# Mamba layer with an FP4 feed-forward: D x added by VectorE, rings of three for convolved x and C groups, dt through DRAM in 16-byte pieces

## Chip, cores and metric

One core of a Trainium2 chip. The metric is the device time of one execution in microseconds; lower is better. The times of the kernel before are the median, lowest and highest of three runs.

## What is computed

Input x has shape 4 x 1024 x 128. A Mamba layer with 256 inner channels, 16 states and a causal convolution of 4 taps comes first, then a feed-forward of width 352 whose activations and weights are rounded to FP4 in blocks of 16. All arithmetic is float32.

```python
def _forward(x, ...):
    xz = x @ in_proj_w.T + in_proj_b
    x_main, z = split(xz)
    xc = silu(conv(x_main) + conv_b)            # causal, depthwise, 4 taps
    ssm = xc @ x_proj_w.T + x_proj_b            # B (16), C (16), one column for delta
    delta = softplus(ssm[..., -1:])
    A = -exp(A_log)
    def step(h, ts):
        h = exp(A * dt) * h + dt * B_t * x_t
        y = einsum('bdn,bn->bd', h, C_t) + D * x_t
        return h, y
    y = scan(step) * silu(z)
    r = y @ out_proj_w.T + out_proj_b + x
    return layernorm(r) * gamma + beta
x = layernorm(x + mamba(x))
x = layernorm(x + ffn_fp4(x))
```

## The kernel before

The four sequences of 1024 tokens are cut into eight halves of 512 tokens. Inner channels lie on partitions in two blocks m = 0, 1 of 128. The program is a pipeline of steps s = 1 to 11. In step s the half f = s is prepared (projection to B, C and delta, transposes to tokens), `early` = s+1 is convolved, g = s-1 runs through the state scan, e = s-2 goes through gate, output projection and the first norms, e2 = s-3 and e3 = s-4 through the feed-forward. Each engine has its own instruction stream, written out by hand: a step has 32 slots u (two for each state n: one for each channel block m), and in each slot an engine issues its fixed share. Engines meet through semaphores alone, and each engine works in order.

The core of a slot is: TensorE builds dt B x for one state and one block in PSUM (`place_dbx`, L1140), VectorE scans it with dA (`scan`, L861), and `place_dbx` of the next state waits for that scan, as there is one PSUM bank per block. ScalarE computes dA = exp(A dt) three states ahead (`exp_dA`, L611) from `dt_rep`, dt repeated over the partitions. GpSimd multiplies the states by C (`times_C`, L445, four `hc` buffers), and TensorE sums them over states in PSUM by transposes (`sum_states`, L1163) some five slots later; `times_C` waits for the sum four states back. The sums of one half start at u=11 of its step and end at u=4 of the next.

y of a half lives in `y_ps` (two banks). Its first writer is `start_y` (L1147 to L1157) at u=9 and u=10: eight products of `xc` with the diagonal matrix `D_diag`, which TensorE sums into the same banks. It waits for `gated`, the gates of the half before. Those follow at u=4 to 7 of the next step: ScalarE drains `y_ps` (`drain_y`), TensorE transposes it back (`turn_y`, L1171, u=6), VectorE multiplies by silu(z) (`gate`, L873, two instructions at u=7), TensorE projects (`out_proj`, L1193, u=11 and 12).

The preparation of half f goes TensorE `ssm_by_channel` (L1105, u=8), ScalarE `drain_rows` (L577, u=9), TensorE `ssm_by_token` (L1112, u=10), ScalarE silu of z and of the feed-forward's gate (L571, L656, u=10), then `drain_ssm` (u=11) with the first part of softplus; TensorE transposes `xc` to tokens in two pairs (`x_by_token`, L1124, u=12 and 14) through the one bank `f_ps`, ScalarE drains each (`drain_x_tok`, L598, u=13 and 15), and `x_transposed` for the half after (L1051, u=15) takes the bank again. GpSimd ends softplus before state 8 and writes `dt_tok`.

SyncE issues all DMAs, in order, each behind its waits. `store_C` writes C of a half to DRAM and `load_C(f, q)` repeats one group of four states over all partitions (1 MB); `C_rep` holds all four groups, so a group waits for the same group of the half before. `spread_dt` writes `dt_tok` (token p + 128 c on partition p, column c) to DRAM in token order, 4 bytes at a time, waits, and reads it back repeated over the partitions. `load_x_epi`, `load_x_front` and `store` move x and the result. Half 0's `dt_rep` is made on chip: TensorE multiplies a diagonal and VectorE copies it out of PSUM (L805).

Of the kernel before, what the change touches and what calls it, by code (L numbers as in the profile page):

```python
# [25 lines left out]
def mamba_fp4_ffn_kernel(  # L26
# [45 lines left out]
    SEL_RING = 2  # L72

# [3 lines left out]
    with ExitStack() as ctx:  # L77
# [25 lines left out]
        D_diag = sb("D_diag", [P, BLKS, P])  # L103
# [6 lines left out]
        xc = sb("xc", [P, 2, BLKS, HALF])  # L110
# [13 lines left out]
        C_rep = sb("C_rep", [P, N, HALF])  # L124
# [67 lines left out]
        C_loaded = [sem(f"C_loaded{q}") for q in range(GROUPS)]  # L192
# [78 lines left out]
        SET_XPROJ, SET_Z, SET_DVE = 18, 19, 23  # L271
# [20 lines left out]
        def _(sp):  # L292
# [16 lines left out]
            def load_C(f, q):  # L309
                if q == 0:  # L310
                    sp.wait_ge(C_stored, 16 * (f + 1))
                if f > 0:
                    sp.wait_ge(hc_ready, N * (f - 1) + GROUP * (q + 1))
                sp.dma_start(C_rep[:, GROUP * q:GROUP * (q + 1), :].rearrange("p n t -> p (n t)"),
                             C_dram[f:f + 1, GROUP * q * HALF:GROUP * (q + 1) * HALF].partition_broadcast(P))\
                    .then_inc(C_loaded[q], 16)
# [66 lines left out]
        def _(pool):  # L383
# [54 lines left out]
            def times_C(j):  # L438
                g, n = j // N, j % N
                if n % GROUP == 0:  # L440
                    pool.wait_ge(C_loaded[n // GROUP], 16 * (g + 1))
                if j >= HC_RING:
# [4 lines left out]
                                C_rep[:, n:n + 1, :].broadcast_to([P, BLKS, HALF]), ALU.mult).then_inc(hc_ready, 1)  # L447
# [83 lines left out]
        def _(act):  # L531
# [14 lines left out]
            def silu_conv_at_once(f):  # L546

                for m in range(BLKS):
                    act.wait_ge(conv_filled, BLKS * f + m + 1)
                    A.activation(xc[:, f % 2, m, :], r_ps if m else f_ps[:, :], ACT.Silu, bias=conv_bias[:, m:m + 1])\  # L550
# [829 lines left out]
```

## Time and profile before

| | us |
|---|---|
| median of three runs | 673.23 |
| lowest, highest | 671.87, 676.22 |
| the profiled execution | 670.96 |
| its span in the profile | 669.2 |

| engine | busy us | share of the span |
|---|---|---|
| TensorE (PE) | 603.3 | 90% |
| its weight loads (PEld) | 502.2 | 75% |
| GpSimd (POOL) | 487.1 | 73% |
| VectorE (DVE) | 471.4 | 70% |
| ScalarE (ACT) | 384.5 | 57% |

TensorE's granted clock is at its higher level through nearly the whole span. A float32 product appears in the profile as two matmul records, so eight products are sixteen. "Chain" means the work that ended last, followed back from the end; its pieces in order of time have a start and a length. In timelines a bracket gives the idle time of the engine before the instruction and what ended it.

### The profile page before, as it was taken

The numbers are of one execution on the slowest core, as the hardware profiler recorded it, in microseconds if no ns is written. First come the engines' busy times: TensorE is split into PE (matmuls) and PEld (weight loads), VectorE is DVE, ScalarE is ACT, GpSimd is POOL, SyncE is SP. The second block draws the span as 40 slices with busy tenths as digits, with TensorE's granted clock in tenths as the row PEclk, the third lists the DMA queues.
The fourth block names the chain that finished last, engine by engine and source line by source line (L and its number), as shares of the span: only waits on it lengthen the run. The fifth ranks groups of instructions, "written<-read, shape, count | busy, mean of one in ns | idle before, by whom it ended". The sixth has DMA issues, their size and how long they took to land.

```text
span 669.2 us, 10999 instructions
## 1 busy us (share of the span) xinstructions
PE 603.3 (90%) x4270; PEld 502.2 (75%) x4270; DVE 471.4 (70%) x703; ACT 384.5 (57%) x645; POOL 487.1 (73%) x356
## 2 busy tenths in 40 slices
PE   6899999999999999999999999999988898892614
PEld 3468887978798888888797979888888788771403
DVE  3488878677669855996589766985599569936431
ACT  2666465846494749475775758484846382424332
POOL 1266878687769976997689886997699879954322
PEclk9799999999999999999999999999999999997767
DMA  3611311221122211421033202121032100000000
GB/s 91 241 44 67 95 65 64 97 80 64 64 79 82 80 64 31 146 80 64 17 97 104 94 24 82 64 79 64 27 134 80 64 17 17 1 1 16 0 16 16
DMA packets 24530, 43.65 MB, mean 65 GB/s; under 512 B 5554, under 2 KB 19358, under 8 KB 20382
## 3 DMA queue, kind: packets, MB, share of 16 engines
q1 hardware_dynamic: 24478, 42.96, 18.8%
q8 instruction: 33, 0.54, 0.4%
q14 instruction: 19, 0.16, 0.1%
HBM read 40.58 MB, written 2.37 MB: 64 GB/s over the span
## 4 chain that ended last, share of the span: by engine, by line
PE 76%; POOL 9%; DVE 7%; issue 4%; ACT 2%; DMA 0%; SPq 0%; POOLq 0%; ACTq 0%; DVEq 0%
PE dbx_ps L1140 29%; PE y_ps L1163 13%; PE f_ps L1059 7%; PE gr_ps L1212 6%; POOL hc L445 4%; PE f_ps L1242 3%; DVE hs L861 2%; PE y_ps L1156 2%; POOL ff_h L485 2%; PE f_ps L1105 2%; PE gr_ps L1225 2%; PE gr_ps L1193 2%; PE f_ps L1094 1%; PE gr_ps L1180 1%; PE y_ps L1171 1%
## 5 line engine op out<-in xcount | busy, mean ns | idle before, releaser
L445 POOL TENSOR_TENSOR hc<-hs,C_rep 128x1024 f32<-128x1024 f32 x128 | 303.4, 2372 | 93.9 <-DVE hs L861 55.6
L1140 PEld LDWEIGHTS dbx_ps<-sel_B,x_tok 128*128 128x128 f32 x2048 | 255.3, 192 | 62.6 <-issue 35.4
L1140 PE MATMUL dbx_ps<-sel_B,x_tok 128*128 128x128 f32 x2048 | 276.0, 278 | 10.2 <-DVE hs L861 9.8
L861 DVE TENSOR_TENSOR_SCAN hs<-dA,h_last,dbx_ps 128x512 f32<-128x512 f32 x128 | 163.0, 1276 | 64.4 <-PE dbx_ps L1140 61.7
L861 DVE TENSOR_TENSOR_SCAN hs<-dA,dbx_ps 128x512 f32<-128x512 f32 x128 | 155.4, 1216 | 63.2 <-PE dbx_ps L1140 59.7
L611 ACT ACTIVATE dA<-dt_rep,A_neg 128x512 f32<-128x512 f32 x256 | 172.3, 715 | 44.3 <-DVE hs L861 27.6
L1163 PE MATMUL y_ps<-ident,hc 128*128 128x128 f32 x1024 | 146.0, 273 | 0.2 <-POOL hc L445 0.2
L1163 PEld LDWEIGHTS y_ps<-ident,hc 128*128 128x128 f32 x1024 | 118.6, 141 | 2.1 <-issue 1.2
L434 POOL TENSOR_SCALAR_AFFINE_SELECT sel_B<-Bdt_tok 128x2048 f32<-128x2048 f32 x32 | 65.2, 2038 | 0.1
L1059 PE MATMUL f_ps<-xT,conv_wT 128*128 128x512 f32 x112 | 58.4, 608 | 0.0
L651 ACT ACTIVATE ff_q<-gr_ps 128x352 f32<-128x352 f32 x32 | 14.8, 464 | 66.4 <-PE gr_ps L1212 66.1
L1212 PE MATMUL gr_ps<-ffn_wT,x1qT 128*128 128x352 f32 x128 | 43.7, 464 | 2.8 <-ACT ff_h L652 2.7
L1225 PE MATMUL gr_ps<-ident,ff_q 128*128 128x128 f32 (+1 forms) x96 | 15.9, 311 | 32.8 <-POOL ff_q L495 32.8
L1225 PEld LDWEIGHTS gr_ps<-ident,ff_q 128*128 128x128 f32 (+1 forms) x96 | 12.3, 154 | 34.6 <-issue 17.8
L485 POOL TENSOR_TENSOR ff_h<-ff_h,ff_q 128x704 f32<-128x704 f32 x16 | 26.8, 1678 | 10.9 <-ACT ff_h L656 10.9
L1212 PEld LDWEIGHTS gr_ps<-ffn_wT,x1qT 128*128 128x128 f32 x128 | 21.8, 190 | 12.3 <-ACT ff_h L652 5.6
L660 ACT ACTIVATE gr_ps<-ff_n_hqT 128x1408 f32<-128x1408 f32 x8 | 10.8, 1348 | 31.1 <-DVE ff_n_hqT L960 31.1
L611 ACT ACT_TABLE_LOAD x22 | 28.2, 1283 | 0.4
L495 POOL TENSOR_TENSOR ff_q<-ff_q,scale_h 128x704 f32<-128x704 f32 x16 | 22.1, 1389 | 7.0 <-DVE ff_q L972 6.4
L1242 PE MATMUL f_ps<-down_wT,ff_n_hqT 128*128 128x128 f32 (+1 forms) x192 | 23.7, 274 | 0.0
L946 DVE TENSOR_REDUCE amax_h<-ff_h 128x44 f32<-128x704 f32 x16 | 13.9, 867 | 13.7 <-POOL ff_h L485 13.7
L1242 PEld LDWEIGHTS f_ps<-down_wT,ff_n_hqT 128*128 128x128 f32 (+1 forms) x192 | 22.6, 191 | 0.7 <-ACT ff_n_hqT L665 0.5
(175 smaller groups left out, 666.3 us busy)
## 6 DMA issues: line engine op xcount, KB each, us to landing
C_rep<-C_dram SPq DMA_DIRECT2D x32, 1024.0 KB, 4.6
x_front<-in_L_attn_x_dram SPq DMA_DIRECT2D x8, 256.0 KB, 2.8
x_epi<-in_L_attn_x_dram SPq DMA_DIRECT2D x8, 256.0 KB, 2.9
out_dram<-out_sb SPq DMA_DIRECT2D x8, 256.0 KB, 2.3
dt_rep<-dt_dram SPq DMA_DIRECT2D x7, 256.0 KB, 4.8
hs<-in_L_attn_in_proj_w_dram SPq DMA_DIRECT2D x1, 256.0 KB, 2.8
C_dram<-ssm_rows SPq DMA_DIRECT2D x8, 32.0 KB, 2.6
ff_h<-in_L_ffn_w_down_dram SPq DMA_DIRECT2D x1, 176.0 KB, 2.3
```

The costliest lines, as they stand in the source:

```text
L434: G.affine_select(out=sel_B[:, turn % SEL_RING, :, :], in_=b.unsqueeze(2).broadcast_to([P, GROUP * CH, P]), compare_op=ALU.is_equal, fill= ...
L445: G.tensor_tensor(hc[:, j % HC_RING, :, :], hs[:, j % H_RING, :].rearrange("p (m t) -> p m t", m=BLKS), C_rep[:, n:n + 1, :].broadcast_to( ...
L485: G.tensor_tensor(v, v, ff_q[:, 2 * i:2 * i + 2, :], ALU.mult).then_inc(hidden_ready, 1)
L495: G.tensor_tensor(q, q, to_blocks(scale_h[:, 2 * QF * i:2 * QF * (i + 1)]), ALU.mult).then_inc(hq_ready, 1)
L611: A.activation(dA[:, j % DA_RING, m, :], dt_rep[:, g % 2, :], ACT.Exp, scale=A_neg[:, m, n:n + 1]).then_inc(dA_ready, 1)
L861: V.tensor_tensor_scan(h, dA[:, j % DA_RING, m, :], dbx_ps[:, m, :], first, ALU.mult, ALU.add)\
L1059: T.matmul(conv_bank(f, m), conv_wT[:, m, tap, :], xT[:, at:at + HALF], start=(tap == 0), stop=False, skip_group_check=True)
L1140: last = T.matmul(dbx_ps[:, m, c * P:(c + 1) * P], x_tok[:, g % 2, c, m * P:(m + 1) * P], sel_B[:, j // GROUP % SEL_RING, n % GROUP * CH + ...
L1163: last = T.matmul(y_slice(c, m), hc[:, j % HC_RING, m, c * P:(c + 1) * P], ident[:, :], is_transpose=True, start=False, stop=(j % N == N - ...
L1212: last = T.matmul(g_ps[:, n, 0:FF], x1qT[:, c * P:(c + 1) * P], ffn_wT[:, n * FF:(n + 1) * FF], start=True, stop=True)
L1225: last = T.transpose(g_ps[0:w, c % 2, i * P:(i + 1) * P], ff_q[:, c, i * P:i * P + w], ident[:, :])
L1242: last = T.matmul(f_ps[:, c * P:(c + 1) * P], hqT[0:w, c, j * P:(j + 1) * P], down_wT[0:w, j, :], start=False, stop=(j == FC - 1), skip_gr ...
```

## The change

D x is no longer summed by TensorE. `start_y` and `D_diag` are gone; the first `sum_states` of a half starts the banks. VectorE adds D x to `y_ps` after the transposes back, in two new instructions (`skip_x`) at u=7, and the gates move to u=8. As `skip_x` reads `xc` two steps after it was written, `xc` becomes a ring of three. `C_rep` becomes a ring of three groups instead of four, so a load waits for the group three before it, and SyncE's order of a step is rewritten. `dt_tok` is written to DRAM as it lies, four columns of a partition together (16 bytes), in an own function ahead of a C load; `dt_rep` then holds the tokens in another order, which `exp_dA` undoes in the way it reads it (a step of four elements), and half 0's copy writes it in the same order.

```diff
+    C_RING = 3
+    XC_RING = 3
-        D_diag = sb("D_diag", [P, BLKS, P])
-        xc = sb("xc", [P, 2, BLKS, HALF])
+        xc = sb("xc", [P, XC_RING, BLKS, HALF])
-        C_rep = sb("C_rep", [P, N, HALF])
+        C_rep = sb("C_rep", [P, C_RING * GROUP, HALF])
...
             def load_C(f, q):
                 if q == 0:
                     sp.wait_ge(C_stored, 16 * (f + 1))
-                if f > 0:
-                    sp.wait_ge(hc_ready, N * (f - 1) + GROUP * (q + 1))
+                turn = GROUPS * f + q
+                at = GROUP * (turn % C_RING)
+                if turn >= C_RING:
+                    sp.wait_ge(hc_ready, GROUP * (turn - C_RING + 1))
...
+            def store_dt(f):
+                sp.wait_ge(dt_chain, 4 * (f + 1))
+                sp.dma_start(dt_dram[f:f + 1, :].rearrange("a (p c) -> p (a c)", p=P), dt_tok[:, :]).then_inc(dt_stored, 16)
             def spread_dt(f):
-                sp.wait_ge(dt_chain, 4 * (f + 1))
-                sp.dma_start(dt_dram[f:f + 1, :].rearrange("a (c p) -> p (a c)", p=P), dt_tok[:, :],
-                             allow_slow_non_contiguous=True).then_inc(dt_stored, 16)
                 sp.wait_ge(dt_stored, 16 * f)
...
             for s in range(1, STEPS):
-                if g is not None:
-                    load_C(g, GROUPS - 1)
+                if g is not None and g > 0:
+                    load_C(g, 2)
                 if e3 is not None:
                     store(e3)
+                if g is not None:
+                    load_C(g, 3)
+                if f is not None:
+                    store_C(f)
                 if e is not None and e + 1 < HALVES:
                     load_x_epi(e + 1)
-                if f is not None:
-                    store_C(f)
-                    load_C(f, 0)
                 if early is not None and early + 1 < HALVES:
                     sp.wait_ge(xT_filled, early + 1)
                     load_x_front(early + 1)
                 if f is not None:
+                    store_dt(f)
+                    load_C(f, 0)
+                    spread_dt(f)
                     load_C(f, 1)
-                    spread_dt(f)
-                    load_C(f, 2)
...
             def exp_dA(j, m):
-                A.activation(dA[:, j % DA_RING, m, :], dt_rep[:, g % 2, :], ACT.Exp,
+                A.activation(dA[:, j % DA_RING, m, :].rearrange("p (c t) -> p c t", c=CH), dt_rep[:, g % 2, :].rearrange("p (t c) -> p c t", c=CH), ACT.Exp,
                              scale=A_neg[:, m, n:n + 1]).then_inc(dA_ready, 1)
...
-            for n in range(BLKS):
-                put(V.tensor_scalar(D_diag[:, n, :], ident[:, :], columns[:, 6 + n:7 + n], None, ALU.mult))
...
-            V.tensor_copy(dt_rep[:, 0, :], y_ps[:, 1, :]).then_inc(dt_spread, 1)
+            V.tensor_copy(dt_rep[:, 0, :].rearrange("p (t c) -> p c t", c=CH),
+                          y_ps[:, 1, :].rearrange("p (c t) -> p c t", c=CH)).then_inc(dt_spread, 1)
...
+            def skip_x(e, m):
+                if m == 0:
+                    dve.wait_ge(y_turned, e + 1)
+                link(V.scalar_tensor_tensor(y_ps[:, m, :], xc[:, e % XC_RING, m, :], columns[:, 6 + m:7 + m], y_ps[:, m, :],
+                                            ALU.mult, ALU.add))
             def gate(e, m):
                 if m == 0:
-                    dve.wait_ge(y_turned, e + 1)
+                    linked()
                     dve.wait_ge(z_ready, e + 1)
...
                     if e is not None and u == 7:
+                        skip_x(e, 0)
+                        skip_x(e, 1)
+                    if e is not None and u == 8:
                         gate(e, 0)
                         gate(e, 1)
...
-            def start_y(g, b):
...
-                        T.matmul(y_slice(c, m), xc[:, g % 2, m, c * P:(c + 1) * P], D_diag[:, m, :],
-                                 start=(c == 2 * b and m == 0), stop=False, skip_group_check=True)
             def sum_states(j, b):
+                g, n = j // N, j % N
+                if n == 0:
+                    if g > 0:
+                        pe.wait_ge(gated, BLKS * g)
+                    else:
+                        pe.wait_ge(dt_spread, 1)
+                        pe.wait_ge(set_dve, SET_DVE)
                 pe.wait_ge(hc_ready, j + 1)
...
-                                        is_transpose=True, start=False, stop=(j % N == N - 1), skip_group_check=True)
+                                        is_transpose=True, start=(n == 0 and c == 2 * b and m == 0),
+                                        stop=(n == N - 1), skip_group_check=True)
...
-                    if g is not None and u in (9, 10):
-                        start_y(g, u - 9)
```

Left out: `times_C` follows the ring's index and semaphore, and every other place that names `xc` takes the index modulo 3.

## Rows read from the trace of the kernel before

**Rows 1.** The page, part 1: busy us, share of the span, instructions.

```profile
PE 603.3 (90%) x4270; PEld 502.2 (75%) x4270; DVE 471.4 (70%) x703; ACT 384.5 (57%) x645; POOL 487.1 (73%) x356
```

**Rows 2.** Busy time, step 5: length, PE, PEld, DVE, ACT, POOL, granted clock, DMA.

```profile
317.10:389.70 72.60, 72.60 (x531) 61.67 (x532) 54.02 (x81) 48.47 (x84) 60.14 (x44) 1.00 0.22 74
```

**Rows 3.** Chain in order of time, step 5: start us, length us, what.

```profile
327.40 1.83 PE f_ps L1105 x4
...
330.32 0.89 PE y_ps L1156 x8
...
332.11 0.89 PE y_ps L1156 x8
...
333.36 1.09 PE dbx_ps L1140 x8
...
342.85 0.44 PE f_ps L1124 x4
...
345.05 0.44 PE f_ps L1051 x4
```

**Rows 4.** Timeline of ACT, step 5: start us, busy us, line, operation, idle before.

```profile
329.27 0.68 ACT L577 ACTIVATE ssm_rows<-f_ps,ssm_bias 33x512 f32<-33x512 f32 x1 [1.01 <-PE f_ps L1105]
...
331.98 1.06 ACT L571 ACTIVATE gate_z<-gate_z 128x1024 f32<-128x1024 f32 x1
332.94 1.36 ACT L656 ACTIVATE ff_h<-ff_h 128x1408 f32<-128x1408 f32 x1
...
341.15 0.57 ACT L598 ACTIVATE x_tok<-f_ps 128x512 f32<-128x512 f32 x1
341.63 1.32 ACT L611 ACTIVATE dA<-dt_rep,A_neg 128x512 f32<-128x512 f32 x2
...
365.72 0.72 ACT L611 ACTIVATE dA<-dt_rep,A_neg 128x512 f32<-128x512 f32 x1 [1.43 <-DMA dt_rep<-dt_dram]
```

**Rows 5.** Timeline of DVE, step 5, the gates and scans 8 and 9.

```profile
326.56 1.26 DVE L878 TENSOR_TENSOR gate_z<-y_ps,gate_z 128x512 f32<-128x512 f32 x2
327.74 1.21 DVE L861 TENSOR_TENSOR_SCAN hs<-dA,dbx_ps 128x512 f32<-128x512 f32 x1
330.43 1.22 DVE L861 TENSOR_TENSOR_SCAN hs<-dA,dbx_ps 128x512 f32<-128x512 f32 x1 [1.48 <-PE dbx_ps L1140]
```

**Rows 6.** Timeline of DVE in steps 1, 2, 8 and 9.

```profile
53.73 1.21 DVE L861 TENSOR_TENSOR_SCAN hs<-dA,dbx_ps 128x512 f32<-128x512 f32 x1
...
114.36 1.27 DVE L861 TENSOR_TENSOR_SCAN hs<-dA,h_last,dbx_ps 128x512 f32<-128x512 f32 x1
...
544.70 2.44 DVE L861 TENSOR_TENSOR_SCAN hs<-dA,h_last,dbx_ps 128x512 f32<-128x512 f32 x2
...
609.60 0.89 DVE L946 TENSOR_REDUCE amax_h<-ff_h 128x44 f32<-128x704 f32 x1 [2.03 <-POOL ff_h L485]
```

**Rows 7.** Chain in order of time, steps 1, 2, 7 and 8.

```profile
55.75 0.89 PE dbx_ps L1140 x8
...
118.77 1.09 PE dbx_ps L1140 x8
...
481.66 2.28 issue
...
524.35 0.66 PE gr_ps L1201 x4
...
548.08 0.89 PE dbx_ps L1140 x8
```

**Rows 8.** Line L627 of ACT: count, ns minimum/median/maximum, first and last start.

```profile
L627 ACT ACTIVATE h_last<-hs x16: 198/202/219, 50.3 to 521.0; 128x8 f32<-128x8 f32 x16
```

**Rows 9.** DMA issues: count, KB each, median us to landing.

```profile
C_rep<-C_dram SPq DMA_DIRECT2D x32, 1024.0 KB, 4.6
...
C_dram<-ssm_rows SPq DMA_DIRECT2D x8, 32.0 KB, 2.6
...
dt_dram<-dt_tok SPq DMA_DIRECT2D x7, 2.0 KB, 9.0
```

More of the change, by code:

```diff
@@ L191, in mamba_fp4_ffn_kernel @@
         C_stored = sem("C_stored")
-        C_loaded = [sem(f"C_loaded{q}") for q in range(GROUPS)]
+        C_loaded = [sem(f"C_loaded{q}") for q in range(C_RING)]
         stored = sem("stored")
@@ L270, in mamba_fp4_ffn_kernel @@
         SET_CONV_ROWS, SET_CONV_W, SET_COLUMNS, SET_TAPS, SET_BIAS, SET_CONV_W1, SET_TAP_T = 1, 10, 11, 13, 15, 16, 17
-        SET_XPROJ, SET_Z, SET_DVE = 18, 19, 23
+        SET_XPROJ, SET_Z, SET_DVE = 18, 19, 21
         FFW_LINKS = 10 * -(-(FW + FF) // (4 * P))
@@ L438, in times_C @@
             def times_C(j):
-                g, n = j // N, j % N
-                if n % GROUP == 0:
-                    pool.wait_ge(C_loaded[n // GROUP], 16 * (g + 1))
+                turn = j // GROUP
+                at = GROUP * (turn % C_RING) + j % GROUP
+                if j % GROUP == 0:
+                    pool.wait_ge(C_loaded[turn % C_RING], 16 * (turn // C_RING + 1))
                 if j >= HC_RING:
@@ L549, in silu_conv_at_once @@
                     act.wait_ge(conv_filled, BLKS * f + m + 1)
-                    A.activation(xc[:, f % 2, m, :], r_ps if m else f_ps[:, :], ACT.Silu, bias=conv_bias[:, m:m + 1])\
+                    A.activation(xc[:, f % XC_RING, m, :], r_ps if m else f_ps[:, :], ACT.Silu, bias=conv_bias[:, m:m + 1])\
                         .then_inc(xc_ready, 1)
@@ L554, in drain_conv @@
                 act.wait_ge(conv_filled, BLKS * f + 1)
-                A.activation(xc[:, f % 2, 0, :], f_ps[:, :], ACT.Identity, bias=conv_bias[:, 0:1]).then_inc(conv_drained, 1)
+                A.activation(xc[:, f % XC_RING, 0, :], f_ps[:, :], ACT.Identity, bias=conv_bias[:, 0:1]).then_inc(conv_drained, 1)
             def silu_conv(f):
                 act.wait_ge(conv_filled, BLKS * f + 2)
-                A.activation(xc[:, f % 2, 1, :], f_ps[:, :], ACT.Silu, bias=conv_bias[:, 1:2]).then_inc(xc_ready, 1)
+                A.activation(xc[:, f % XC_RING, 1, :], f_ps[:, :], ACT.Silu, bias=conv_bias[:, 1:2]).then_inc(xc_ready, 1)
                 act.wait_ge(conv_drained, f - 1)
-                A.activation(xc[:, f % 2, 0, :], xc[:, f % 2, 0, :], ACT.Silu).then_inc(xc_ready, 1)
+                A.activation(xc[:, f % XC_RING, 0, :], xc[:, f % XC_RING, 0, :], ACT.Silu).then_inc(xc_ready, 1)
             def drain_z(f, m):
@@ L1104, in ssm_by_channel @@
                 for m in range(BLKS):
-                    last = T.matmul(to, xproj_T[:, m, :], xc[:, f % 2, m, :], start=(m == 0),
+                    last = T.matmul(to, xproj_T[:, m, :], xc[:, f % XC_RING, m, :], start=(m == 0),
                                     stop=(m == BLKS - 1))
@@ L1145, in y_slice @@
                 return y_ps[:, c // 2, (c % 2) * DI + m * P:(c % 2) * DI + (m + 1) * P]
-            def start_y(g, b):
-                if g > 0:
-                    pe.wait_ge(gated, BLKS * (g - 1) + b + 1)
-                else:
-                    pe.wait_ge(dt_spread, 1)
-                    pe.wait_ge(set_dve, SET_DVE)
-                for c in (2 * b, 2 * b + 1):
-                    for m in range(BLKS):
-                        T.matmul(y_slice(c, m), xc[:, g % 2, m, c * P:(c + 1) * P], D_diag[:, m, :],
-                                 start=(c == 2 * b and m == 0), stop=False, skip_group_check=True)
-            def sum_states(j, b):
+            def sum_states(j, b):
+                g, n = j // N, j % N
[5 more added lines that the diff above has]
+                        pe.wait_ge(set_dve, SET_DVE)
                 pe.wait_ge(hc_ready, j + 1)
```

8 lines of the change are left out of this document (4 added, 4 removed).

## The prediction, made before the changed kernel ran

> **What bounds the kernel now.** I read the page's engine shares first, then the busy time by stretch, then the chain that ended last in order of time, and last each engine's timeline around the places the diff touches. The shares put TensorE (PE) at 90%, with GpSimd (POOL) and VectorE (DVE) near 70% and ScalarE (ACT) at 57% [rows 1]. An average does not say who sets the pace, so the stretch comes next: in step 5 (s=5) PE is busy for the whole 72.60 us at full granted clock [rows 2], and steps 3 to 6 are alike. There a microsecond less of PE is a microsecond less of the step, as long as nothing else comes to wait. Step 7 has no conv for a later half, and from `sum_states` of state 0 (end 481.66) to the x1q transposes (524.35) its chain runs over POOL [rows 7]. In step 8 the chain is PE up to state 0's sum, then POOL and DVE. The tail is serial, over all engines.
>
> Slots u = 0 to 31 are those of the program's loops; dbx u and scan u are the placing and the scan of slot u.
>
> **D x leaves PE.** `start_y` is eight products per half, in the chain two pieces of 0.89 us at u=9 and u=10 [rows 3]: 1.78 us a step, 14 us over eight halves. That is the upper bound of the gain; what follows asks how much of it the next waiter takes back.
>
> **What DVE gets.** Two `skip_x` over 128x512, one operand and the result in PSUM. The nearest row is the two gates, 1.26 us for both, with 1.18 from the first gate to the next scan [rows 5]; I take the same. Below, nothing but zero is excluded (they can't be free); above, I allow 1.5 for both, for the scalar column and the write to PSUM. They take the gates' place at u=7, and the gates go behind scan 8. In step 5 the skips follow scan 7 at 326.56, scan 8 starts at 327.74 as before, the gates run to 330.1, and scan 9 starts at 330.43, where its dbx lets it start anyway [rows 5]. So in steps 3 to 7 the addition is hidden in the 1.48 us that DVE idles before scan 9, under `ssm_by_channel`'s 1.83 us on PE [rows 3, 5]. Without that cover it costs about 1.2 us on the path.
>
> PE is now early. Its dbx 11 needs scan 9, which ends at 331.65; 0.04 us later (the delay from L1105's end to `drain_rows` [rows 3, 4]) it starts, takes 1.09 us and ends at 332.78 instead of 333.36 + 1.09 = 334.45 [rows 3, 5]: a gain of 1.67 there.
>
> **Who waits next: ACT.** From `drain_rows` at 329.27, ACT works without a gap until it has drained the first pair of x transposes: 341.15 + 0.57 = 341.72 [rows 4]. Nothing in this chain moves. PE's second pair, `x_by_token(f, 1)` at u=14, waits for that drain. Before, PE came there at 342.85 [rows 3]; with 1.67 less it comes at 341.18 and stands. It starts at 341.76 and needs 0.66 us instead of 0.44, as four transposes after a wait do [rows 7]: end 342.42 instead of 343.29. A gain of 0.87 us is left in each of steps 3 to 6: 3.48.
>
> **The other steps.** Step 1: DVE also quantises weights without a gap; scan 10 ends at 53.73 + 1.21 = 54.94 whatever PE does [rows 6], so dbx 12 ends at 56.07 instead of 56.64 [rows 7]: 0.57. Step 2 has no `gate_up` at u=8: scan 8 starts at 114.36, two scans take 2.44 and the gates between them 1.18, to 117.98 [rows 5, 6]; dbx 11 ends at 119.11 instead of 119.86 [rows 7]: 0.75. Step 7: the POOL chain starts at state 0's sum, ahead of the ACT wait: 1.67. Step 8 has no `ssm_by_channel`, so the cover is gone: scan 9, so far back to back with scan 8, ends at 544.70 + 2.44 + 1.18 = 548.32, and dbx 11 at 549.45 instead of 548.97 [rows 6, 7]: a loss of 0.48. Tail: the last gates come 1.2 us later, but DVE idles 2.03 us before `amax_of_h` [rows 6]: nothing.
>
> **Rings and SyncE's order.** `xc` in three parts only makes room for `skip_x` a step later. A C group now waits for the group three before it; between that group's last `times_C` and its own use lie two groups, half a step, against 4.6 us for a load [rows 9]. On SP, `store_C` goes ahead of `load_x_epi`, earlier than before; `load_C(g, 3)` waits for the first group of its own half and holds `store_C` until about when the rows are ready; `load_C(f, 0)` now stands behind `store_dt`, which waits for dt in mid-step, and is wanted half a step later; `load_x_front` keeps its place. All at nothing, hidden under those half steps; if a C load did come late, POOL's `times_C` would stand, then PE's sums, 4.6 us a time.
>
> **dt through DRAM.** The store lands after 9.0 us in pieces of 4 bytes [rows 9]. The new one has a quarter of the pieces and no C load in front of it; its load has `load_C(f, 0)` in front. Bounds for the store: the 2.6 us of C's store and 9.0 [rows 9]; I take 4. ACT's wait for dt (1.43 us at 365.72 [rows 4]) goes. I cost that at nothing: PE does not wait for what ACT does next. At 9.0 the wait stays, and costs as little.
>
> **The price that no row shows.** Every exp of dA now reads `dt_rep` with a step of 16 bytes. A gain is excluded, since the count of elements stays: lower bound nothing. Upper bound: the per-element share doubles. Silu over 1408 and 1024 elements takes 1.36 and 1.06 us [rows 4], 0.78 ns an element, so 0.40 us for 512. The nearest row is `save_h`, ACT's read with a long step: 202 ns [rows 8], with nothing to be seen, but over 8 elements a doubling is 6 ns and would hardly show. I take nothing, by that row, and keep 0.40 as an end of the range. DVE's write of `dt_rep` for half 0 with the same step happens once, under the first dbx.
>
> The Trainium skill speaks against this edit ("Advanced Engine Details and Errata", section "Memory Cachelines"): SBUF has lines of 16 bytes, at least two hits on a line are needed to absorb the access latency, and a different line per access has a penalty. Each element of these reads lies in a line of its own; no run here shows what that costs. By that rule the sum is the first rival's.
>
> **Sum.** 0.57 + 0.75 + 3.48 + 1.67 - 0.48 = 6.0 us less. The profiled execution took 670.96 us, so its like would take 665.0. The median of the three runs is 673.23, 2.3 us above it; on that scale the forecast is **667.2 us**.
>
> **Rivals.**
> 1. *The exps slow down (the other side).* With p more per exp, ACT's chain after `ssm_by_channel` grows by 4p up to the first x drain and by 6p up to the second (slots 9 to 15), and `x_transposed` at u=15 waits for the second: 341.63 + 1.32 + 0.57 + 6p, then 0.04 + 0.66. With p = 0.40 it ends at 346.62 instead of 345.49 [rows 3, 4]: 1.13 us more a step. Steps 2 to 6 lose 5.65, step 1 keeps 0.57, step 7 some 0.5 (DVE follows a late dbx 15), step 8 loses 0.48: +5.1, **678.3 us**. It decides from p of about 0.2. For it: a chain without slack. Against it: no row shows a price.
> 2. *A part of that price*, p near 0.2: steps 2 to 6 break even, 1 and 7 give some 2 us, 8 takes 0.5: about **671.7**; nothing would be seen in the time.
> 3. *ACT's chain does not hold PE*: steps 3 to 6 keep 1.67 each, 9.2 in all, **664.0**. Against it: the drain's end at 341.72 and the wait in the code.
>
> **Chances.** Forecast 0.42, rival 1 0.34, rival 2 0.16, rival 3 0.08. The forecast's own range is 665 to 670. For 8 in 10 the range must reach past rival 1 and to rival 3: 664 to 681. A change of 1% is 6.7 us, about what a measurement of this kernel can tell from none. Rival 3 and some three tenths of the forecast exceed it: faster 0.20. So do over four tenths of rival 1: slower 0.15. The same 0.65.
>
> **What would show it.** The profile after should have no `D_diag` group on PE and 16 `skip_x` on DVE near 0.65 us each; dA's exps still near 0.71 us (near 1.1 is rival 1, the first row to look at); a PE wait of some 0.6 us ended by ACT's `x_tok` drain in steps 3 to 6 (none is rival 3), and steps of about 71.7 us instead of 72.6; PE waiting for scan 9 in steps 2 and 8; ACT's wait for dt gone. The forecast is wrong if exps are slower, if `skip_x` takes over 0.75 us or stalls beside POOL, or if `times_C` waits for a DMA.

## The result and the profile after

The changed kernel is slower: 686.55 us median of six runs (683.56 to 687.89) beside 674.03 for the kernel before in the same job. The ratio is 1.0174, with a 95% interval of 1.0136 to 1.0213. The forecast was 667.2 in a range of 664 to 681, so the time lies past the upper end and on the other side of the kernel before. The profiled execution took 683.56 us, its span 681.8; before it was 670.96 and 669.2.

The page of the kernel after, part 1 (as [rows 1]) and one row of part 5 (out<-in, shapes, count | busy us, mean ns | idle before):

```profile
PE 597.8 (88%) x4142; PEld 493.9 (72%) x4142; DVE 481.2 (71%) x717; ACT 512.4 (75%) x645; POOL 488.5 (72%) x356
...
L619 ACT ACTIVATE dA<-dt_rep,A_neg 128x512 f32<-128x512 f32 x256 | 305.2, 1241 | 8.1 <-DVE hs L868 4.7
```

The same group on the page of the kernel before:

```profile
L611 ACT ACTIVATE dA<-dt_rep,A_neg 128x512 f32<-128x512 f32 x256 | 172.3, 715 | 44.3 <-DVE hs L861 27.6
```

PE is busy for only 5.5 us less, although D x took 14 us of it; stretches at a lower clock, shown below, put part of that back. ACT has 128 us more, and the exps make it: 305.2 us beside 172.3, or 1241 ns each beside 715. So an exp is 0.53 us longer. This was the first row that the prediction told to look at.

DVE's timeline after in step 5 (start us, busy us, as [rows 5]):

```profile
332.46 1.39 DVE L884 SCALAR_TENSOR_TENSOR y_ps<-xc,columns,y_ps 128x512 f32<-128x512 f32 x2
333.76 1.21 DVE L868 TENSOR_TENSOR_SCAN hs<-dA,dbx_ps 128x512 f32<-128x512 f32 x1
334.88 1.26 DVE L892 TENSOR_TENSOR gate_z<-y_ps,gate_z 128x512 f32<-128x512 f32 x2
336.32 2.33 DVE L868 TENSOR_TENSOR_SCAN hs<-dA,dbx_ps 128x512 f32<-128x512 f32 x2 [0.18 <-PE dbx_ps L1157]
```

The chain after in order of time, step 8 (start us, length us, what):

```profile
555.41 1.39 DVE y_ps L884 x2
...
557.90 1.26 DVE gate_z L892 x2
559.16 1.20 DVE hs L868
...
560.40 1.16 PE dbx_ps L1157 x8
```

The addition of D x is where it was expected and costs what was allowed: 1.39 us for two, between 1.26 and 1.5 (one alone takes 0.74 in the mean, where 0.65 was expected). In step 5 scan 9 (at 336.32) still waits for PE, so DVE hides it; in step 8 skips, gates and scans are the chain.

The chain after in step 5, in order of time, beside [rows 3]:

```profile
333.29 1.85 PE f_ps L1122 x4
...
335.17 0.68 ACT ssm_rows L585
...
342.06 1.25 ACT dA L619
...
346.89 2.38 ACT dA L619 x2
349.27 0.48 ACT x_tok L606
349.75 0.04 issue
349.80 0.99 PE f_ps L1141 x4
350.79 1.71 PE dbx_ps L1157 x8
352.50 1.37 PE y_ps L1176 x8
353.87 0.44 PE f_ps L1068 x4
```

Before, this stretch of the chain was PE alone. Now it leaves PE at the end of `ssm_by_channel` and runs over ACT, from `drain_rows` to the first `drain_x_tok`: 335.17 to the drain's end at 349.75 is 14.58 us, where it was 329.27 to 341.72, 12.45 [rows 4]. The difference, 2.13, is four exps of 0.53 more each. Four pieces of this chain, among the lines left out, are instructions that ACT's timeline calls ACT_TABLE_LOAD, 1.28 us each (at 337.13, 340.76, 344.07 and 345.59): 5.1 us of the chain, before as after, and no run below tried to do without one. And then something that no step of the prediction had: once PE goes on, its groups take 0.99, 1.71 and 1.37 us where such groups take 0.66, 0.89 and 0.87 elsewhere in the chains.

Busy time by stretch after (columns as [rows 2]): the step, then the wait and what follows it.

```profile
322.92:398.48 75.56, 73.01 (x515) 61.54 (x515) 55.44 (x84) 64.46 (x85) 60.37 (x43) 0.98 0.22 71
...
347.50:349.50 2.00, 0.22 (x3) 0.00 (x0) 1.85 (x6) 2.00 (x3) 2.00 (x2) 1.00 0.00 0
349.50:351.00 1.50, 1.20 (x6) 1.20 (x7) 0.00 (x0) 1.50 (x3) 1.47 (x1) 0.66 0.00 0
351.00:353.00 2.00, 2.00 (x12) 2.00 (x11) 0.40 (x1) 2.00 (x3) 1.28 (x2) 0.50 0.00 0
353.00:355.00 2.00, 2.00 (x18) 2.00 (x17) 1.85 (x5) 1.22 (x3) 1.03 (x1) 0.90 0.03 8
```

The wait in the view of waits after (us in all, times, longest):

```profile
PE f_ps L1141 <- ACT x_tok L606: 11.4, 6, 2.1
```

PE stands still for about 2 us ahead of `x_by_token`, and right behind that the granted clock is 0.50, the lower of its levels (1.2 instead of 2.4 GHz). The three groups take 0.33 + 0.82 + 0.50 = 1.65 us more for it.

DMA issues after (us to landing), as [rows 9]:

```profile
dt_rep<-dt_dram SPq DMA_DIRECT2D x7, 256.0 KB, 5.7
...
dt_dram<-dt_tok SPq DMA_DIRECT2D x7, 2.0 KB, 1.4
```

The dt store lands in 1.4 us instead of 9.0, and ACT's wait for dt has gone from the view of waits.

### The profile page after: what moved, and what is told of

Same layout as the page of the kernel before. It is cut to its first block, busy times and chain, and to the rows that moved or that the text cites. A ratio compares the mean times of both kernels' runs of the same rounds, so it can differ in the third digit from the quotient of the medians.

```text
span 681.8 us, 10771 instructions
## 1 busy us (share of the span) xinstructions
PE 597.8 (88%) x4142; PEld 493.9 (72%) x4142; DVE 481.2 (71%) x717; ACT 512.4 (75%) x645; POOL 488.5 (72%) x356
## 4 chain that ended last, share of the span: by engine, by line
PE 64%; ACT 15%; DVE 9%; POOL 6%; issue 6%; DMA 0%; SPq 0%; DVEq 0%; POOLq 0%; ACTq 0%
PE dbx_ps L1157 24%; PE y_ps L1176 11%; PE f_ps L1076 7%; PE gr_ps L1226 6%; ACT dA L619 5%; DVE hs L868 3%; PE f_ps L1256 3%; POOL hc L453 2%; ACT L619 2%; PE gr_ps L1239 2%; PE f_ps L1122 2%; POOL ff_h L493 1%; ACT ff_h L664 1%; ACT L600 1%; PE f_ps L1111 1%
## 5 line engine op out<-in xcount | busy, mean ns | idle before, releaser
L619 ACT ACTIVATE dA<-dt_rep,A_neg 128x512 f32<-128x512 f32 x256 | 305.2, 1241 | 8.1 <-DVE hs L868 4.7
L1176 PE MATMUL y_ps<-ident,hc 128*128 128x128 f32 x1024 | 149.1, 277 | 0.0
L1176 PEld LDWEIGHTS y_ps<-ident,hc 128*128 128x128 f32 x1024 | 121.8, 144 | 1.8 <-issue 1.2
L493 POOL TENSOR_TENSOR ff_h<-ff_h,ff_q 128x704 f32<-128x704 f32 x16 | 26.8, 1683 | 10.9 <-ACT ff_h L664 10.9
```

The lines of the kernel that those rows point to most:

```text
L493: G.tensor_tensor(v, v, ff_q[:, 2 * i:2 * i + 2, :], ALU.mult).then_inc(hidden_ready, 1)
L619: A.activation(dA[:, j % DA_RING, m, :].rearrange("p (c t) -> p c t", c=CH), dt_rep[:, g % 2, :].rearrange("p (t c) -> p c t", c=CH), ACT.Exp,
L1176: last = T.matmul(y_slice(c, m), hc[:, j % HC_RING, m, c * P:(c + 1) * P], ident[:, :], is_transpose=True, start=(n == 0 and c == 2 * b an ...
```

## The experiments

"Step" is the time from one `ssm_by_channel` to the next, mean of steps 3 to 6 in the profiled execution. Ratios are to the kernel before in the same job, with the 95% interval. The kernel before had medians from 670.5 to 675.3 us in the several jobs, and two kernels with the same steps ("the same, D x on PE" and "copy, D x on PE, drain earlier") have ratios of 1.0006 and 0.994 in two jobs. So ratios of different jobs that lie within 0.7% tell little; the steps are finer.

| kernel | us | ratio | step us |
|---|---|---|---|
| before | | | 72.63 |
| after | 686.55 | 1.0174 [1.0136, 1.0213] | 75.23 |
| dt undone | 673.58 | 0.997 [0.9942, 0.9998] | 73.27 |
| dt alone | 682.12 | 1.0097 [1.007, 1.0124] | 74.47 |
| rings and order alone | 679.92 | 1.0069 [1.0044, 1.0094] | 74.89 |
| copy into order | 667.31 | 0.9952 [0.9933, 0.9971] | 71.74 |
| the same, D x on PE | 670.77 | 1.0006 [0.9993, 1.002] | 72.63 |
| copy, two states stepped | 681.73 | 1.0198 [1.0159, 1.0237] | 74.65 |
| dt undone, dt first | 669.27 | 0.9977 [0.996, 0.9994] | 71.74 |
| copy, drain earlier | 667.18 | 0.9877 [0.9833, 0.9922] | 71.31 |
| after, drain earlier | 685.34 | 1.0136 [1.0096, 1.0176] | 75.60 |
| copy, D x on PE, drain earlier | 671.78 | 0.994 [0.9919, 0.9961] | 72.63 |
| after, x one slot later | 672.06 | 0.9956 [0.9941, 0.9972] | 72.74 |
| after, 8-byte pieces | 667.08 | 0.9878 [0.9847, 0.991] | 71.97 |
| copy, both drains earlier | 665.11 | 0.9855 [0.9829, 0.9881] | 71.07 |
| copy, x one slot later | 662.57 | 0.9818 [0.9787, 0.9848] | 71.07 |
| 8-byte pieces, x one slot later | 665.1 | 0.9849 [0.9823, 0.9874] | 71.07 |

### Which part costs

**The dt part undone**, all else kept:

```diff
-                sp.dma_start(dt_dram[f:f + 1, :].rearrange("a (p c) -> p (a c)", p=P), dt_tok[:, :]).then_inc(dt_stored, 16)
+                sp.dma_start(dt_dram[f:f + 1, :].rearrange("a (c p) -> p (a c)", p=P), dt_tok[:, :],
+                             allow_slow_non_contiguous=True).then_inc(dt_stored, 16)
...
+                A.activation(dA[:, j % DA_RING, m, :], dt_rep[:, g % 2, :], ACT.Exp,
```

> The changed kernel with its dt part undone: dt goes to DRAM in 4-byte pieces in the order of the tokens, dt_rep is read contiguously by the exps and copied contiguously for half 0; D x stays on VectorE, the rings and SyncE's new order stay. Theory A (the exps' 16-byte step costs 0.53 us each, and ScalarE's chain from drain_rows to drain_x_tok with four exps in it holds TensorE in each step): exps back at 0.71 us, no wait of TensorE on drain_x_tok over 1 us, time 665 to 671 us, so some 16 to 20 us under the changed kernel. Rival B (D x on VectorE, the rings or SyncE's order cost it, and the slow exps lie beside other work): exps back at 0.71 us, but the time stays at 680 to 687 us. Between 673 and 680: both have a share.

The ratio falls from 1.0174 to 0.997, and TensorE's longest wait on the drain from 2.1 us to 0.5. But 673.6 lies between the two theories: D x and the rest, with fast exps, gain only 0.3%.

**The dt part alone**, in the kernel before (the same three places the other way round):

> The kernel before with the dt part alone: dt stored in 16-byte pieces, dt_rep permuted, the exps read it with a 16-byte step, half 0's copy strided; D x stays on TensorE, four groups of C, SyncE's order of before. Theory A: exps at 1.24 us, ScalarE's stretch from drain_rows to the first drain_x_tok goes from 11.9 to 14.0 us in steps 3 to 6 and TensorE waits there; 1.1 us of that were free before, so 1 us a step or more in steps 2 to 7, and more if TensorE's clock falls after the wait: 678 to 688 us. Rival B: exps at 1.24 us, time 671 to 676 us.

682.1 us, as theory A had it. The step grows by 1.84 us. The prediction's first rival puts a number on this: up to the second drain the chain grows by 6p, so with p = 0.53 `x_transposed` ends at 341.63 + 1.32 + 0.57 + 3.18 + 0.70 = 347.40 instead of 345.49, 1.91 us a step. So the mechanism of that rival was right, with its working.

**The rings and SyncE's order alone**, in the kernel before; D x stays on TensorE, dt stays at 4 bytes:

```diff
+    C_RING = 3
+    XC_RING = 3
...
+                if g is not None and g > 0:
+                    load_C(g, 2)
...
+                    store_dt(f)
+                    load_C(f, 0)
+                    spread_dt(f)
                     load_C(f, 1)
```

> The kernel before with the rings and SyncE's order alone: xc in three buffers, C in three groups, SyncE's transfers in the order of the changed kernel (dt stored on its own ahead of C's group 0); D x on TensorE by D_diag, dt in 4-byte pieces, exps contiguous. Theory A: nothing of it is on the path, 671 to 676 us, the wait for C's groups on GpSimd under 1 us in all. Rival B (C's groups come too late from a ring of three): GpSimd's products wait for C_loaded and the time is over 677 us. The difference of the kernel with the dt part undone from this one is D x alone: theory A wants -3 to -7 us, rival B over 0.

Theory A misses: 0.7% slower. Rival B has the time but not the reason, since GpSimd waits for no C group. (The kernel with the dt part undone is 6.3 us under this one, which theory A wanted for D x alone.) The chain of this kernel in step 4 shows the cause:

```profile
281.16 10.27 DMA dt_dram<-dt_tok
291.43 0.02 issue
291.45 5.74 DMA dt_rep<-dt_dram
297.19 0.02 issue
297.21 0.72 ACT dA L621
...
299.25 0.70 ACT xc L569
299.94 0.04 issue
299.99 1.13 PE f_ps L1104 x2
```

The 4-byte store takes 10.3 us and dt_rep's load 5.7, now with C's group 0 issued between them. ACT waits for dt 28.0 us in seven halves (12.9 before), and as it works in order, the silu of `xc` behind that exp is late, and PE stands at the z projection that follows. So the new order needs the faster store, and it explains why the kernel with the dt part undone gave back so little: its wait for dt is 31.1 us.

### What the 16-byte step costs by itself

The kernel with the dt part undone, and eight kinds of exps by state:

```diff
+                if kind == 0:
+                    A.activation(to, src, ACT.Exp, scale=sc).then_inc(dA_ready, 1)
...
+                elif kind == 3:
+                    A.activation(rows(to, 4), steps(src, 4), ACT.Exp, scale=sc).then_inc(dA_ready, 1)
...
+                elif kind == 6:
+                    A.activation(steps(to, 4), rows(src, 4), ACT.Exp, scale=sc).then_inc(dA_ready, 1)
```

> The kernel without the dt part, but the 16 states' exps read dt_rep and write dA in eight ways, by state modulo 8, each on a line of its own, which permutes the tokens of dA (the output is another one): 0 contiguous, two dimensions; 1 contiguous, written as three dimensions; 2, 3, 4, 5 read with a step of 8, 16, 32 and 64 bytes and written contiguously; 6 read contiguously and written with a step of 16 bytes; 7 both with 16 bytes. Theory A1 (a read that needs another 16-byte line for each element costs): 0 and 1 at 0.71 us, 2 between (two elements a line), 3, 4 and 5 all near 1.24, 6 near 0.71, 7 near 1.24. Rival A2 (the third dimension of the pattern costs): 1 also near 1.24. Rival A3 (any step but 4 bytes costs the same): 2 at 1.24 as well, and 6 above 0.71 where the write is stepped. The time of the whole isn't compared.

Its output is another one, as the tokens of dA are permuted. Its groups of instructions on ACT (busy us, mean ns | idle before), a line for each kind:

```profile
L636 ACT ACTIVATE dA<-dt_rep,A_neg 128x512 f32<-128x512 f32 x32 | 38.8, 1245 | 2.9 <-DVE hs L891 2.9
L644 ACT ACTIVATE dA<-dt_rep,A_neg 128x512 f32<-128x512 f32 x32 | 38.4, 1259 | 1.8 <-DVE hs L891 1.8
L638 ACT ACTIVATE dA<-dt_rep,A_neg 128x512 f32<-128x512 f32 x32 | 37.8, 1231 | 1.8 <-DVE hs L891 1.8
L640 ACT ACTIVATE dA<-dt_rep,A_neg 128x512 f32<-128x512 f32 x32 | 36.8, 1179 | 3.0 <-DVE hs L891 2.9
L642 ACT ACTIVATE dA<-dt_rep,A_neg 128x512 f32<-128x512 f32 x32 | 35.6, 1224 | 0.0
L634 ACT ACTIVATE dA<-dt_rep,A_neg 128x512 f32<-128x512 f32 x32 | 23.7, 770 | 0.0
L630 ACT ACTIVATE dA<-dt_rep,A_neg 128x512 f32<-128x512 f32 x32 | 22.7, 719 | 27.9 <-DMA dt_rep<-dt_dram 24.1 <-DVE dt_rep L835 3.6
L632 ACT ACTIVATE dA<-dt_rep,A_neg 128x512 f32<-128x512 f32 x32 | 21.9, 710 | 0.1
```

Contiguous 0.72 us (L630), a third dimension costs nothing (L632: 0.71), a read step of 8 bytes almost nothing (L634: 0.77), and of 16, 32 and 64 bytes 1.25, 1.23 and 1.18 (L636, L638, L640): theory A1. It missed at one place: a contiguous read with a write step of 16 bytes costs as much, 1.22 (L642), and both together no more, 1.26 (L644). So the price hangs on one element per 16 bytes on either side, and isn't paid twice.

Five eighths of this kernel's exps are slow, and yet its one run took 671.87 us, beside 673.58 for the kernel with the dt part undone. The states between `drain_rows` and the first drain are 8 and 9, kinds 0 and 1: the fast ones. One run of a kernel with permuted tokens is a hint, no more; the section on the chain puts it to the test.

### The other parts without the stepped exps

One copy per half on ACT puts dt into token order, and the exps read that:

```diff
+        dt_flat = sb("dt_flat", [P, 2, HALF])
...
                         act.wait_ge(dt_loaded, 16 * g)
+                        A.activation(dt_flat[:, g % 2, :].rearrange("p (c t) -> p c t", c=CH),
+                                     dt_rep[:, g % 2, :].rearrange("p (t c) -> p c t", c=CH), ACT.Copy).then_inc(dt_in_order, 1)
+                        act.wait_ge(dt_in_order, g)
...
+                A.activation(dA[:, j % DA_RING, m, :], dt_flat[:, g % 2, :], ACT.Exp,
```

> The changed kernel with all its parts, but ScalarE puts dt_rep into the order of the tokens once per half (one copy of 128x512 that reads with the 16-byte step, into a buffer of its own) and the 32 exps of the half read that contiguously. Theory A (the stepped exps alone took the gain of the other parts; the 16-byte store is worth having): one copy of about 1.2 us a half, exps at 0.71 us, TensorE's wait on drain_x_tok gone, steps 3 to 6 under 72.6 us, time 664 to 670 us beside 675 for the kernel before. Rival B (D x on VectorE or the rings cost by themselves): 673 to 680 us. Rival C (the copy takes the place of the stepped exps, since ScalarE then starts the half 1.2 us later): 670 to 675 us.

> The kernel of the run before this one (16-byte dt, one copy into order, rings, SyncE's order) with D x back on TensorE by D_diag and no products on VectorE. Theory A (the rings and SyncE's order cost only because dt's 4-byte store of 9 to 10 us, with C's group 0 ahead of dt_rep's load, came later; with 16 bytes that is gone): 671 to 676 us, as the kernel before, and D x alone is worth 3 to 7 us. Rival B (the rings or the order cost by themselves): 677 to 684 us, as with the 4-byte store (679.9).

Theory A holds in both, but for 0.2 us (670.77 where 671 to 676 was expected, beside 670.52 for the kernel before in that job). With D x back on PE (`D_diag` and `start_y` put back) the steps are those of the kernel before, 72.63, and the ratio is 1.0006: the rings, the order and the quick store cost nothing together. With D x on VectorE the step is 71.74, 0.89 less. The chain of that kernel in step 5 shows what holds the rest:

```profile
336.28 1.34 ACT dA L624 x2
337.62 0.49 ACT x_tok L608
338.11 0.04 issue
338.16 0.66 PE f_ps L1145 x4
```

PE waits for ACT's drain and then needs 0.66 us for four transposes: the prediction's next waiter, and its 0.87.

### The chain or ScalarE's load

The kernel with the copy, but states 8 and 9 read the permuted dt with the step, 4 of a half's 32 exps:

```diff
+                if g > 0 and n in (8, 9):
+                    A.activation(dA[:, j % DA_RING, m, :].rearrange("p (c t) -> p c t", c=CH),
+                                 dt_rep[:, g % 2, :].rearrange("p (t c) -> p c t", c=CH), ACT.Exp,
```

> The kernel with the copy into order, but the exps of states 8 and 9 (4 of the 32 of a half, the four that stand between drain_rows and the first drain_x_tok in ScalarE's order) read the 16-byte pieces with the step; the other 28 are contiguous; half 0 is all contiguous. Theory A (what costs is the chain from drain_rows to drain_x_tok with four exps in it): these four alone bring back most of the loss, 1.5 to 2.9 us in each of steps 2 to 7, so 9 to 17 us above the kernel with the copy, and TensorE's wait on drain_x_tok is back. Rival B (ScalarE's load as a whole costs, 17 us a half): an eighth of the loss, 1 to 2.5 us above the kernel with the copy.

14.4 us more than with the copy, for an eighth of the slow exps: the chain it is. Two of its steps, busy time by stretch:

```profile
256.14:329.92 73.78, 71.36 (x515) 59.88 (x514) 56.65 (x84) 50.86 (x80) 60.34 (x44) 1.00 0.20 73
329.92:405.45 75.53, 73.01 (x515) 61.53 (x514) 55.67 (x83) 51.52 (x84) 60.26 (x44) 0.98 0.21 71
```

One step without the lower clock is 73.78 us, 2.04 above the copy's, about four times 0.53; one with it is 75.53, 1.75 more, and PE's busy time grows by 1.65 with as many matmuls. The wait is 2.1 us in both (11.4 us in six, longest 2.1, in this kernel too), so a wait of 2 us doesn't bring the lower clock each time.

**Two remedies for the changed kernel as it is.** ACT's first drain ahead of state 9's exps:

```diff
                     if f is not None and u == (13 if s == 1 else 11):
                         drain_ssm(f)
+                        if s > 1:
+                            drain_x_tok(f, 0)
...
-                    if s > 1 and f is not None and u in (13, 15):
-                        drain_x_tok(f, (u - 13) // 2)
+                    if s > 1 and f is not None and u == 15:
+                        drain_x_tok(f, 1)
```

> The changed kernel as it is (all 32 exps of a half read with the 16-byte step), with the first drain_x_tok put straight behind drain_ssm: two stepped exps, not four, stand between drain_rows and that drain. Theory A (the chain costs, not ScalarE's load): the drain ends 2.5 us earlier, TensorE's wait of 1.9 us on it goes, and with it the stretches at the lower clock: steps 3 to 6 at 71 to 73 us where they were 75.5, time 664 to 674 us, 0 to 6 us under the kernel before. Rival B (17 us a half more of ScalarE are the cost): 682 us or more.

Theory A misses: no gain, and the time is where rival B had it. But the wait has only gone to the next drain, whose place in ACT's order, behind all six exps, is unchanged (L1070 is `x_transposed`):

```profile
PE f_ps L1070 <- ACT x_tok L606: 12.8, 6, 2.7
```

Or PE comes later, with work of its own ahead of the waits:

```diff
-                    if s > 1 and f is not None and u in (12, 14):
-                        x_by_token(f, (u - 12) // 2)
-                    if early is not None and u == (16 if s == 1 else 15):
+                    if s > 1 and f is not None and u in (12, 15):
+                        x_by_token(f, (u - 12) // 3)
+                    if early is not None and u == 16:
                         x_transposed(early)
```

> The changed kernel as it is, with TensorE's second x_by_token one slot later (from u = 14 to 15) and x_transposed from 15 to 16: a place_dbx and a sum_states, 1.77 us, stand ahead of the wait for drain_x_tok, which ScalarE ends no earlier than before. Theory A (TensorE idles 1.9 us there, and its clock falls behind the idle stretch): the wait shrinks to 0.1 to 0.5 us, no stretch of the lower clock between 50 and 600 us, steps at 72 to 74 us, time 666 to 677 us. Rival B (the clock falls for another reason, or the wait only moves to x_transposed, behind the second drain): lower-clock stretches stay or the step stays at 74 us and over, 678 us or more.

As theory A had it: 0.4% under the kernel before, with all exps still at 1.24 us. A step of it, busy time by stretch:

```profile
325.77:398.56 72.79, 71.55 (x516) 59.87 (x515) 55.75 (x83) 64.23 (x84) 60.42 (x44) 1.00 0.23 74
```

Its largest row of waits for a drain:

```profile
PEld f_ps L1141 <- ACT x_tok L606: 2.9, 5, 0.6
```

With waits of at most 0.6 us the clock stays at its higher level in these steps, and 2.5 us a step are back. Only two groups of transposes on PE have another place, and ACT has as much to do as before, so ACT's load as a whole, rival B of the run before, isn't the cost.

### Where dt's order and the rest of D x stay

**dt first**: the kernel with the dt part undone, `spread_dt(f)` ahead of `load_C(f, 0)`.

> The changed kernel with its dt part undone (673.6 us), and in SyncE's order dt_rep's load put ahead of C's group 0 (store dt, load dt, C groups 0 and 1). Theory A (4-byte pieces are slow by themselves, C's group 0 only delays the load): the dt store stays at 8.7 to 10.9 us, dt_rep's load goes from 6.6 to under 5 us, ScalarE's wait for it from 31 to 15 to 22 us in 7, time 668 to 672 us. Rival B (C's group 0 is what makes the store slow): the store falls under 5 us, ScalarE's wait nearly goes, time under 668 us. Rival C: C's group 0 comes late and GpSimd waits for it: no faster than 673 us.

Theory A in the main: the store stays slow, ACT's wait falls from 31.1 to 11.4 (15 to 22 were expected) and the step to 71.74. But its numbers missed. The load hardly changes, 6.1 us beside 6.6, where under 5 was expected. It is the store that lands sooner: in 8.1 us, a little under the 8.7 to 10.9 expected, where the chain with the C group behind it has pieces of 9.7 to 11.4 (dt part undone). So 4-byte pieces are slow by themselves, and a C group that moves at the same time makes them slower, which is rival B's reason in part. What cost was dt's lateness, and C's group 0 made it.

**8-byte pieces**: the whole change, but two tokens at a time.

```diff
+                sp.dma_start(dt_dram[f:f + 1, :].rearrange("a (q p c) -> p (a q) c", p=P, c=2),
...
+                A.activation(dA[:, j % DA_RING, m, :].rearrange("p (q c t) -> p q c t", q=2, c=2), dt_rep[:, g % 2, :].rearrange("p (q t c) -> p q c t", q=2, c=2), ACT.Exp,
```

> The changed kernel with all its parts, but dt goes through DRAM in pieces of 8 bytes, not 16 (two pieces a partition, 256 in all), and the exps read with a step of 8 bytes; no copy, no order changed. Theory A (the price is that of the 16-byte step, since two elements of 8 bytes' step took 0.77 us in the run of read steps): exps at 0.77 us, the store lands in 2 to 5 us, steps 3 to 6 at 71.8 to 72.3 us, time 1 to 4 us under the kernel before. Rival B (256 pieces are as slow as 512, near 9 us, and dt is late again): exps at 0.77 us, but ScalarE waits for dt_rep as with 4 bytes, time within 2 us of the kernel before or above it. Rival C (any step costs in this place): exps over 1 us and the time 5 us or more above the kernel before.

Theory A. The line of its exps (ns minimum/median/maximum, first and last start):

```profile
L620 ACT ACTIVATE dA<-dt_rep,A_neg x256: 740/768/803, 28.3 to 571.1; 128x512 f32<-128x512 f32 x128
```

The store lands in 3.9 us, ACT doesn't wait for it, and the step is 71.97, as expected. The time misses: 8.3 us under the kernel before of that job, where 1 to 4 were expected; the spans of the profiled executions, 666.5 and 669.2, differ by 2.7. So the whole change, made with half the piece, is worth 1.2% in its job and 0.4% by the spans.

**The rest of D x.** Of 1.78 us a step 0.89 had come back. The first drain earlier, with D x on VectorE and on TensorE (the edit as above):

> The kernel with the copy into order (3.2 us under the kernel before), and on ScalarE the first drain_x_tok put straight behind drain_ssm, ahead of the two exps of state 9. Theory A (ScalarE's chain up to that drain is what TensorE meets next, so of the 1.78 us a step that D x took only 0.88 came back): steps 3 to 6 fall from 71.75 to 70.9 or 71.1 us, time 3 to 5 us under the kernel with the copy, so 6 to 8 us under the kernel before. Rival B (something else, VectorE's scans or GpSimd's products, holds the step at 71.75): no change, 2 to 4 us under the kernel before. Rival C (the exps of state 9 then come late for their scan): slower than the kernel with the copy.

> The kernel with the copy into order and D x back on TensorE (as fast as the kernel before), with the first drain_x_tok put straight behind drain_ssm. Theory A (with start_y on TensorE, the drain is done before TensorE asks for it): steps stay at 72.6 us, time within 1.5 us of the kernel before; the difference to the same kernel with D x on VectorE is then D x at its full worth, 1.6 to 1.8 us a step in steps 3 to 6. Rival B (the earlier drain helps by itself): 2 us or more under the kernel before.

With D x on PE the step stays at 72.63, as theory A had it. Its time misses: 3.4 us under the kernel before of that job, where 1.5 were allowed. Since its profile is that of the kernel without the move, which had 1.0006 in another job, I read this as the jobs' own difference; it wasn't tried further. With D x on VectorE it falls to 71.31, less far than the 70.9 to 71.1 expected: the second drain holds 0.3 us at `x_transposed`. With both drains earlier, or with PE's side moved:

> The kernel with the copy into order and the first drain_x_tok behind drain_ssm (8 us under the kernel before), with the second drain_x_tok one slot earlier as well, between the two exps of state 10. Theory A (TensorE's gap of 0.32 us a step at x_transposed is the wait for that drain): the gap goes, steps 3 to 6 at 70.9 to 71.1 us, time 7 to 10 us under the kernel before. Rival B (ScalarE then waits there for TensorE's second x_by_token and its exps come late): steps at 71.3 us or more, 5 to 8 us under.

> The kernel with the copy into order, ScalarE's order untouched, and TensorE's second x_by_token one slot later (u = 15) and x_transposed from 15 to 16. Theory A (the 0.9 us of D x that didn't come back are TensorE's wait for the first drain): 1.77 us of work ahead of that wait cover it, steps 3 to 6 at 70.9 to 71.3 us, time 6 to 9 us under the kernel before. Rival B (something past the drains holds the step): steps at 71.75 us, 2 to 4 us under the kernel before.

Both reach 71.07, so D x is then worth 72.63 - 71.07 = 1.56 us a step. The first's time is 10.2 us under the kernel before, at the end of the 7 to 10 expected. The second's time is 12.8 us under the kernel before, more than theory A's 6 to 9; its profiled execution has a span of 661.5 us beside 669.2, which is 7.7. A step of the second:

```profile
322.55:393.59 71.04, 70.91 (x516) 59.91 (x515) 55.47 (x83) 49.50 (x84) 60.26 (x44) 1.00 0.24 76
```

It is the fastest of all: 662.57 us, ratio 0.9818, better than both kernels. Without the copy, by 8-byte pieces and the same move on PE:

> The changed kernel with all its parts, dt in pieces of 8 bytes (exps at 0.77 us, no copy), and TensorE's second x_by_token one slot later, x_transposed from u = 15 to 16. Theory A (the 0.9 us a step between 8 bytes alone, 71.95, and the copy with x later, 71.07, are the wait for the first drain): steps 3 to 6 at 71.0 to 71.3 us, time 11 to 14 us under the kernel before, the same as the copy with x later. Rival B (the exps' 0.06 us apiece and the store's 4.8 us then hold the step elsewhere): steps at 71.5 us or more, 7 to 10 us under.

The same steps; 10.1 us under the kernel before, a little less than expected, ratio 0.9849. The remedies add up.

## Why the prediction was wrong

**The step that failed** is "The price that no row shows": "I take nothing, by that row". An exp costs 0.53 us more, and the upper bound, 0.40, was too low as well. The reason given was `save_h`, 202 ns for 8 elements [rows 8], of which the text itself says that a doubling would hardly show; a row that can't show a price is no ground for taking it at zero. The bound was a doubling of 0.78 ns an element; 0.53 us over 512 is 1.03 ns on top.

The rule of the Trainium skill that was weighed there ("Advanced Engine Details and Errata", section "Memory Cachelines": lines of 16 bytes, two hits on a line needed) spoke against the edit, and the traces agree: two elements a line take 0.77 us, one takes 1.25.

**The first rival** had the mechanism, its place and its formula, at 0.34. With p = 0.53 its step grows by 1.91 us and the sum is five times that, less 0.57 (step 1) and about 0.5 (step 7), plus 0.48 (step 8): +9.0. Measured between the profiled executions: +12.6. What is missing, 3.6, is the clock, which no step had: after, three of the steps 3 to 6 had a stretch at the lower clock and took 75.42 to 75.56 us, one had none and took 74.41. That is 1.1 us for each, and a fourth stretch lies in step 7 (its price there taken to be the same): 4.4. The formula is a little high in return: the step without the lower clock grew by 1.78, not 1.91, and step 2 by 1.44.

**D x off PE** brought nothing here, and worse. With the stepped exps, D x on PE gives 74.47 us (the dt part alone; longest wait for the drain 1.1 us, clock at its higher level in these steps), D x on VectorE 74.41 where the clock held and 75.5 where it fell (wait 2.1). ACT's chain sets the end of the wait either way; PE only comes to it sooner and stands longer.

**What held**, in kernels with contiguous exps:
- the next waiter and its size: 0.87 us left in each of steps 3 to 6 by the prediction, 0.89 measured;
- `skip_x` hidden in steps 3 to 7, and the loss in step 8, 0.48 by the prediction. Between the kernels with the copy, D x on VectorE and on PE, the lead in the chain is 543.31 - 536.15 = 7.16 us at the end of step 7's last dbx and 549.16 - 542.71 = 6.45 at the end of dbx 11: a loss of 0.71. The sum, 6.0, is near this lead. But only 3.8 of it is left at the end (spans of 665.7 and 669.5), where the prediction saw no loss in the tail: the lead is still 638.29 - 632.04 = 6.25 at the last half's fourth `gate_up`, which then takes 2.73 us at a granted clock of 0.50 with D x on VectorE and 1.47 at 1.00 with D x on PE. So the clock, which no step had, took part of the gain here too;
- the rings at nothing: 1.0006 with the quick store.

**What held by luck.** "At 9.0 the wait stays, and costs as little" is wrong: with the 4-byte store the new order costs 2.3 us a step (rings and order alone, 74.89; 1.7 without the one step of four that had a stretch at the lower clock, 76.68). PE does wait for what ACT does next, by way of the silu of `xc`. It did no harm because the store landed in 1.4 us, below the lower bound of 2.6.

## What to carry to other kernels

Where an engine's chain has no slack, an operand read in another pattern is a price to be measured first: four exps of 32 set the loss here, and keeping two elements together (8 bytes) took it away. A wait isn't gone when its first place is: look for the next wait on the same producer, and give the waiting engine work to put ahead of it. And an engine that comes sooner to a wait which something else ends has gained nothing, and on TensorE may lose its clock.

## What was not expected of the hardware

- ScalarE over 128x512 float32: 0.72 us contiguous, 0.77 with a step of 8 bytes, 1.18 to 1.26 with 16 bytes and more, and as much when only the write is stepped (1.22). VectorE's one copy of half 0's `dt_rep` out of PSUM went from 0.69 to 1.07 when it wrote with the step of 16 bytes, and stayed at 0.69 with 8.
- TensorE's clock fell to its lower level behind four of the five waits of about 2 us after (steps 3, 4, 5 and 7, not 6), for some 1.65 us of lost work a time, and behind three of five with two states stepped. The kernel with the first drain moved has both cases in one trace behind waits of 2.7 us, steps of 74.48 us at clock 1.00 and of 75.84 at 0.98. Why it fell behind some of these waits and not behind others stays open. Behind the waits of 1.1 us (dt alone, and step 2 after) there was no such stretch.
- A store of 2 KB landed in 8 to 11 us in 512 pieces of 4 bytes, 3.9 in 256 of 8 and 1.4 in 128 of 16 (3.2 with a C group ahead of it in the dt part alone).
